# Gate logits of chunks 1 to 7: high and low weights side by side in one stationary matrix, two matmuls in place of three, and the exponentials of both shares multiplied by VectorE

## The diff under test

A new matrix GHL [128, 128] holds the 64 high columns of the gate's weights and beside them the 64 low columns; GpSimd fills it once, before the attention stage. The logits are then two matmuls: GHL by high tokens and GHL by low tokens. Rows 0 to 63 of the result are the high weights' share, rows 64 to 127 the low weights' share (which now also holds low by low). The exponential is taken of all 128 rows, as before. After the turn, ScalarE copies the low share's exponentials from PSUM to `t2` where it formed `1 + exp` before; VectorE multiplies them by the high share's exponentials in PSUM, adds 1, and takes the reciprocal as before. The number of VectorE steps counted by the chain's semaphore goes from 37 to 39 a chunk.

```diff
+        GHL = sb("GHL", [P, P], F32R)
...
+        gw_set, g_lows = sem("gw_set"), sem("g_lows")
...
+            g.tensor_copy(GHL[:, 0:NE], wh(GW)[:, 0:NE]).then_inc(gw_set, 1)
+            g.tensor_copy(GHL[:, NE:], wl(GW)[:, 0:NE]).then_inc(gw_set, 1)
             g.memset(PRS[:, :].bitcast(F32), 0.0).then_inc(m_zero, 1)
...
             def plus_one(c):
                 act.wait_ge(g_tr, c)
-                s.activation(tiles4(t1), tiles4(PA[:, :])[:, :, 0:NE], ACT.Copy, bias=1.0).then_inc(g_use, 1)
+                s.activation(tiles4(t2), tiles4(PA[:, :])[:, :, NE:], ACT.Copy).then_inc(g_lows, 1)
...
             def gate_logits(c):
                 pe.wait_ge(c_lo, c)
                 cols = ncols(c, CHUNK)
-                three(PA[:, :], wh(GW), wl(GW), YHI[:, cols], YLO[:, cols], start=True, stop=True).then_inc(g_mm, 1)
+                pe.wait_ge(gw_set, 2)
+                mm(PA[:, :], GHL[:, :], YHI[:, cols], start=True, stop=False)
+                mm(PA[:, :], GHL[:, :], YLO[:, cols], start=False, stop=True).then_inc(g_mm, 1)
...
-            PER = 37
+            PER = 39
...
                 elif step == "invert":
-                    dve.wait_ge(g_use, c)
+                    dve.wait_ge(g_lows, c)
+                    ch.did(v.tensor_tensor(tiles4(t1), tiles4(t2), tiles4(PA[:, :])[:, :, 0:NE], ALU.mult))
+                    ch.settle()
+                    op(v.tensor_scalar(t1, t1, 1.0, None, ALU.add))
                     v.reciprocal(sig, t1).then_inc(g_sig, 1)
```

## What the kernel has to compute

```python
def _gate(x, gate_w, gate_bias):
    scores = jax.nn.sigmoid(x @ gate_w.T)
    sc = scores + gate_bias[None, :]
    ...
    tw = jnp.take_along_axis(scores, tidx, axis=1)
    tw = tw / (tw.sum(-1, keepdims=True) + 1e-20)
    return (tidx, tw * SCALE)
...
def body(acc, ws):
    wg, wu, wdn, cw = ws
    hmid = jax.nn.silu(x @ wg) * (x @ wu)
    return (acc + cw[:, None] * (hmid @ wdn), None)
```

## The kernel as it stood

| what | before |
|---|---|
| time, median of 3 runs | 919.51 us (916.57 to 920.2) |
| the profiled execution, time | 919.46 us |
| its span | 917.7 us |
| PE busy | 879.9 us (96%) |
| VectorE (DVE) busy | 747.0 us (81%) |
| ScalarE (ACT) busy | 554.3 us (60%) |
| GpSimd (POOL) busy | 571.1 us (62%) |
| 700 to 800 us: PE, DVE, ACT, POOL busy | 100.00, 80.93, 62.59, 65.37 us |
| granted TensorE clock, 700 to 800 us | 1.00 |
| L792, `1 + exp` on ACT, seven times | 375 ns each |
| L1596, reciprocal on DVE, seven times | 1,746 ns each |

### Its profile

How to read it: one execution, slowest core, us unless ns; L and a number is a source line. 1 busy time by engine, 2 the same in 40 slices (tenths; PEclk the granted TensorE clock), 3 DMA queues, 4 the chain that set the end, 5 groups by cost and what they waited for, 6 DMA issues and landing times.

```text
span 917.7 us, 19244 instructions
## 1 busy us (share of the span) xinstructions
PE 879.9 (96%) x5228; PEld 693.0 (76%) x5228; DVE 747.0 (81%) x1634; ACT 554.3 (60%) x910; POOL 571.1 (62%) x666
## 2 busy tenths in 40 slices
PE   3888799999999999999999999999999999999997
PEld 2666577777777777888887887887887887887886
DVE  4886787898889888797798798798798798797664
ACT  0454467767777778655655655655656656656554
POOL 5213755566556678676576576576567667567665
PEclk9999899999999999999999999999999999999999
DMA  9200233333333433343343344344334334334431
GB/s 345 96 0 1 44 53 51 55 50 55 50 56 48 58 60 114 113 133 121 116 134 124 120 131 130 116 131 127 126 119 135 120 121 133 118 122 133 137 127 57
DMA packets 65599, 93.57 MB, mean 102 GB/s; under 512 B 11136, under 2 KB 30720, under 8 KB 65296
## 3 DMA queue, kind: packets, MB, share of 16 engines
q1 hardware_dynamic: 65400, 92.84, 36.9%
q0 software_dynamic: 96, 0.10, 0.1%
q10 hardware_dynamic: 56, 0.05, 0.0%
HBM read 77.15 MB, written 3.15 MB: 87 GB/s over the span
## 4 chain that ended last, share of the span: by engine, by line
PE 87%; DVE 7%; ACT 2%; POOL 1%; issue 1%; DMA 1%; POOLq 0%; DVEq 0%; ACTq 0%
PE PS L872 7%; PE PS L873 7%; PE PS L874 7%; PE PT L872 7%; PE PT L874 7%; PE PT L873 7%; PE PB L1300 6%; PE PB L1299 6%; PE PB L1302 6%; PE PS L1045 4%; PE PB L1081 3%; PE PT L1068 3%; PE PT L1070 3%; PE PS L1028 2%; PE PS L1047 2%
## 5 line engine op out<-in xcount | busy, mean ns | idle before, releaser
L1861 DVE TENSOR_TENSOR BUF<-PS,CWB 128x512 f32<-128x512 f32 x256 | 175.4, 685 | 78.9 <-ACT PS L806 77.8
L806 ACT ACTIVATE PS<-PS 128x512 f32<-128x512 f32 x256 | 149.0, 582 | 134.8 <-PE PS L874 133.9
L1526 DVE TENSOR_REDUCE PRS<-PS 128x2 fp32r<-128x512 f32 (+1 forms) x192 | 128.4, 685 | 18.8 <-PE PS L1028 10.8
L1869 DVE TENSOR_TENSOR BUF<-BUF,PT 128x512 f32<-128x512 f32 x192 | 132.0, 687 | 9.8
L582 POOL TENSOR_TENSOR WL<-BUF,WH 128x512 fp32r<-128x512 f32 x64 | 83.0, 1297 | 54.8 <-ACT WH L816 54.8
L582 POOL TENSOR_TENSOR PRY<-BUF,PRY 128x512 fp32r<-128x512 f32 x64 | 83.7, 1308 | 51.0 <-ACT PRY L816 51.0
L582 POOL TENSOR_TENSOR PRX<-BUF,PRX 128x512 fp32r<-128x512 f32 x64 | 84.0, 1312 | 48.1 <-ACT PRX L816 47.7
L698 ACT ACTIVATE BUF<-PT 128x1536 f32<-128x1536 f32 x64 | 92.9, 1452 | 28.6 <-PE PT L1070 28.5
L872 PE MATMUL PS<-YHI,GUH 128*128 (+1 forms) x264 | 104.8, 397 | 0.0
L873 PE MATMUL PS<-YLO,GUH 128*128 (+1 forms) x264 | 103.7, 393 | 0.0
L874 PE MATMUL PS<-YHI,GUL 128*128 (+1 forms) x264 | 103.3, 391 | 0.0
(11 more groups left out here) (382 smaller groups left out, 2195.4 us busy)
## 6 DMA issues: line engine op xcount, KB each, us to landing
CWB<-CWD SPq DMA_DIRECT2D x512, 128.0 KB, 2.8
YLO<-YHI SPq DMA_DIRECT2D x96, 48.0 KB
YLO<-HL SPq DMA_DIRECT2D x93, 48.0 KB
GUW<-gu SPq DMA_DIRECT2D x1, 4224.0 KB, 16.7
WD<-wd SPq DMA_DIRECT2D x1, 2112.0 KB, 21.4
X<-x SPq DMA_DIRECT2D x4, 512.0 KB, 5.9
out<-X SPq DMA_DIRECT2D x8, 256.0 KB, 2.7
YHI<-HL SPq DMA_DIRECT2D x32, 48.0 KB
```

What stands on the lines that cost most here:

```text
L806: s.activation(EG[u % 3], EG[u % 3], ACT.Silu).then_inc(e_silu, 1)
L1526: v.tensor_reduce(M2[gr % 2][:, at:at + 32 * (512 // k):32], PS[:, bank * 512:(bank + 1) * 512].rearrange("p (j k) -> p j k", k=k), AX.X, ...
L1861: v.tensor_tensor(SIL[u % 2], EG[u % 3], CW[u % SLOTS], ALU.mult).then_inc(e_act, 1)
L1869: v.tensor_tensor(PRF[u % 4], SIL[u % 2], EU[u % 3], ALU.mult).then_inc(e_prod, 1)
```

## Forecast, written ahead of the run

The prediction took TensorE to set the expert stage's pace. It weighed 1.6 us saved against VectorE lateness, expecting -1.6 to +2 us, most likely about -0.5 us, and forecast 919.0 us, range 916.0 to 923.0 us.

## Timing with the edit

The edit hardly moved the run time (+0.35%).

The changed kernel takes 921.06 us (median of 13 runs, 920.0 to 923.51) against 918.13 us (median of 13 runs, 916.23 to 920.23): the ratio is 1.0035, 95% interval 1.0023 to 1.0047. It is slower by about 3 us, and the interval leaves out both no difference and a gain.

What follows compares the result with a forecast made beforehand.

Steps and rivals of the forecast that it cites:

- 0.23 us a chunk: Logits in the expert stage: removing one 512-column matmul saves about 0.23 us in each of seven chunks, 1.6 us in all.
- 0.8 us: Before the reciprocal: two added 256-element VectorE steps with the wait between them cost 0.8 us a chunk.
- a TensorE start 0.3 us late: Gate matmul behind unit 20's products: if all 0.8 us arrives, TensorE starts 0.3 us late a chunk.
- The step that failed: VectorE between reciprocal and tightest place: some idling and shorter waits on GpSimd let less than 0.8 us arrive.
- the two long steps: VectorE at the tightest place: steps of 32 and 256 elements took 0.88 and 1.48 us, seemingly waits on GpSimd.
- the likeliest case: Whole kernel: less lateness arrives than was added, so the change most likely gives about -0.5 us.
- the bound: Whole kernel: all 0.8 us arrives, the saved 0.23 us a chunk is gone, up to 2 us slower in all.
- 0.53 us of room: Tightest place: products end at 819.92 us and the gate matmul needing their bank starts at 820.45 us.
- The strongest way to a slower kernel: Added scalar step drawn out, VectorE 1.7 us behind; 1.2 us reaches TensorE in each of seven chunks, 8 us, for 928 us.

## Looking back

### Why the prediction missed, and what the loss is

**The main cause.** The change puts two steps on VectorE ahead of the reciprocal, and they make VectorE 0.99 us late. From there to the products of unit 20 VectorE stands idle for more than 0.04 us in one place only, 0.18 us in both kernels, and there it waits for GpSimd. So in the fifth chunk, as in the second to sixth, the lateness arrives whole at those products, 0.98 us. The gate matmul of unit 23 needs the bank that these products read, and the kernel before had 0.70 us of room there. TensorE, which otherwise runs matmul behind matmul, waits and restarts: 0.52 to 0.58 us in each of the first six chunks and 0.41 us in the last. With the VectorE half of the change alone, all three logits matmuls kept, the kernel took 921.67 us against 917.76 before (ratio 1.0032, 1.0021 to 1.0043); with the two-matmul half alone, GpSimd's two copies in it, it took 918.44 us (1.0003, 0.9992 to 1.0014).

**What the removed matmul is worth.** The prediction took 0.23 us a chunk, all of it on the path. The matmul does cost about that, but TensorE then stands at the turn of the exponentials until ScalarE has them, and ScalarE's table load starts behind an earlier copy and not behind the logits. The two gaps that hold logits and turn went from 5.26 to 5.18 us: 0.08 us is left. With this half alone a chunk took 70.07 us against 70.16. And once TensorE waits at the gate of unit 23, even that is lost, as the wait's end is set by VectorE.

**What the added steps cost.** The prediction took 0.8 us, from a 256-element step of 0.42 us; it is 0.99 us. The multiplication, which reads PSUM, takes 0.41 us and 0.45 from start to start. The addition takes 0.54 us from start to start, and it ends 0.15 us after a GpSimd subtraction that was running when it began (799.63 against 799.48 us), so here too part of the time looks like a wait. That part wasn't measured alone.

**Where it would show.** The prediction named the right place and order: the products of unit 20 and the gate behind them, little room, and a TensorE start 0.3 us late if everything arrives. The runs showed that mechanism: the start of the gate of unit 23 is 0.34 us late in the fifth chunk.

**The step that failed** is the one after it: "VectorE idles a little on the way, and the two long steps look like waits on GpSimd that a late start would shorten, so I expect less to arrive". It is true that they look like waits on GpSimd, and for the 256-element step it was shown: with GpSimd's subtraction of unit 19 cut to two columns, that step went from 1.50 to 0.42 us, and the changed kernel took 918.96 us, ratio 0.9999. It is false that the late start of this change shortened them. GpSimd subtracts what VectorE has just multiplied, so when VectorE is late GpSimd is as late (0.98 us at the subtraction of unit 19), and the two steps met the same subtractions: 0.87 and 1.49 us before, 0.87 and 1.50 us after. With the addition left out of the changed kernel, so one added step, the lateness there was 0.47 us, with both 0.99 us: nothing was absorbed. Only in the last chunk did idle time take up a part: VectorE had idled 0.23 us there, and 0.67 us arrived. The Trainium skill, SBUF — State Buffer, section "SBUF: two separate sides", describes such a wait: VectorE and GpSimd share one pair of SBUF ports, and a VectorE instruction in a two-port mode, or one with two SBUF inputs against a GpSimd instruction that reads SBUF, excludes the other engine's for the whole instruction, in favour of whichever starts first. The traces agree: the step reads two SBUF tensors, starts 0.08 us behind GpSimd's subtraction and ends 0.28 us after it does (678.05 against 677.77 us).

**The sum.** The prediction put the likeliest case at 0.5 us under the kernel before and 2 us over it as the bound; measured is a loss of 2.9 us by the medians and 3.1 us by the traces. Two errors in the bound cancelled by luck. It took 0.8 us of lateness and 0.53 us of room, read in the last chunk, which leaves 0.27 us; the fifth chunk has 0.98 and 0.70 us, which leaves 0.28 us. What made the bound too low is what it put at nothing: 0.06 us from the products' end to the gate's start, and some 0.12 us for the restart, so 0.46 us a chunk. The likeliest case was too low because it assumed absorption and counted the saved 0.23 us. That 921.06 us lies between 916.0 and 923.0 us says little for the reasoning, as that range holds a gain and a loss alike. The strongest way to a slower kernel, a scalar step drawn out by GpSimd until VectorE is 1.7 us behind, did not happen with two steps (and 0.42 and 0.88 us, the steps it was built on, add up to 1.3 us). It happened with a third, an addition of 0: that step took 1.32 us, VectorE was 2.36 us behind, and the kernel took 931.79 us, against 917.38 before.

### What to carry to other kernels

Before moving work from the engine that is full to a neighbour that shows idle time, find the tightest place downstream in the neighbour's queue, here 0.70 us of room at one gate out of 33, and pass the added time to it undiminished unless a trace shows idle time that it doesn't drag along. Read that room in several passes: here it was 2.96 us in the first, 0.69 to 0.73 us in five, and 0.53 us in the last. A wait between two engines that feed each other can move with them and absorb nothing. And a gain on the full engine counts only up to its next wait: 0.22 us shrank to 0.08 us one unit on.

### What the runs showed of the hardware

Some VectorE steps between SBUF operands are drawn out to the end of a GpSimd subtraction that began first: 1.50 us against 0.42 us for the same 256-element step, and 1.32 us for a single-input addition that its neighbour did in 0.52 us. A few hundredths of a microsecond can decide it: the same 128-element step took 0.28 us where the two started together, and 1.43 us where GpSimd was 0.03 us ahead. The reciprocal of 256 elements took 1.74 to 1.75 us, with GpSimd at work for 1.6 us of it in the kernel before and for none of it in the kernel with three added steps, and the products with one operand in PSUM took 0.63 to 0.69 us throughout; neither shows such a wait. A TensorE wait costs more than its own length: behind the one at the gate of unit 23 the next matmul started 0.34 us on in place of 0.23.
